# Squares and scales of a second norm taken apart in ScalarE's order, in a three-phase transformer block on eight cores

## The chip, the cores and the metric

The kernel runs on all 8 cores of one Trainium2 chip, two dies of four cores. Each core takes two of the 16 sequences, with no exchange between cores. The metric is the device time in microseconds of the slowest core; lower is better.

## What is computed

The reference is one layer: a gated linear recurrence with a short convolution and a small memory, a SiLU feed-forward block behind a second norm, and then a mixture of experts. What matters here is the first part, cut to its core (the outer layer norm, LN, has no weights):

```python
x0 = LN(x)                                   # 16 x 2048 x 1024, two sequences a core
h = rmsnorm(x0)
local = causal_depthwise_conv(h, conv_w)     # 7 taps
decay = clip(sigmoid(h @ Wdecay), 0.05, 0.95)
gate = sigmoid(h @ Wgate)
state = linear recurrence over time of gate * h with decay
mem = (h @ Wk) @ M.T @ Wmem * mem_scale
mixed = x0 + concat(local, state, mem) @ Wc
h2 = rmsnorm(mixed)                          # the second norm
ff = silu(h2 @ Wg) * (h2 @ Wup) @ Wdown      # second phase
x1 = x + LN(mixed + ff)
out = x1 + LN(experts(LN(x1)) + shared(LN(x1)))   # third phase
```

## The kernel before

**Phases.** Each core works through three phases. The first, up to about 660 us, makes `mixed` and `h2` for 8 blocks (F = 0 to 7) of 512 rows; a block is four tiles of 128 rows (tt = 0 to 3), G = 4 F + tt counts tiles, and a sequence is four blocks. `mixed` goes to `scr_mix` and `h2` to `scr_h` in HBM. The second phase is the feed-forward block, the third the experts. Each engine has its own program, written by hand in order; semaphores tie them together.

**TensorE, block F.** For each of 8 columns of 128 channels it makes two products of 8 matmuls (WdV, then WgV, line 836), and after every second column the convolution (line 818). Then k = h @ Wk (line 846, 16 matmuls), and for each tile 36 combining matmuls (line 869): 16 of `Wc1V,locT`, 4 of `YV,kT`, 16 of `Wc2V,stT`. The first of them waits for `kT` and `locT`. Behind tile 2 it turns the next block's normed rows `hn` (line 767, `turn_x`), then combines tile 3, and goes on to block F + 1. Block 0 has in addition the folding of the memory matrices between k and the combining.

**VectorE, block F.** `decay` for each column c: clip of `dk` (line 1151), gate times h (1152), a scan `cd` (1154), a product (1156), a second scan `st_f` (1161). It begins when both sigmoids of the column are there. Then the row statistics of block F + 1 (1127, 1131), and for each tile the residual `xr` (1192, and 1199 behind the combining matmuls). `block_stats` (1141 to 1144) turns GpSimd's powers into scale and bias `NMSc` of the next rows.

**ScalarE, block F.** The function `scalar_program` is the one that is changed. For each column it makes the sigmoids `dk` (line 1511) and `gt` (1513), copies `locT` (1517) every second column, and scales the state into `stT` (1481). The sigmoid of column c waits for the scan of column c - 2, whose buffer it takes. Then come `kT` (1522), the last two `stT`, four `hn` (1463, `normed(F + 1)`), and the second norm of the tiles. For a tile this is `normed2(G)`: a Square of `xr` with its sum taken into `SQc` (1491), a wait for GpSimd, and an Identity with the scale `R2c` (1493). Tile 0 is done before, tiles 1 to 3 behind the eight `hT` (1472, `take_x(F + 1)`), which hand the turned rows to TensorE.

**GpSimd, block F.** First the weight casts for the second phase (lines 609 and 613, five a block in blocks 1 to 4, four in block 5), then `block_rstd(F + 1)` (629 to 633) and `halo(F + 1)`, then for each tile an addition (647) and a power (649) which makes `R2c`.

**SyncE** stores `mixed` rows as they are ready, loads the rows of block F + 2 into the buffers of `xr` once `h2` of each tile is made, and stores `h2`.

Of the kernel before, what the change touches and what calls it, by code (L numbers as in the profile page):

```python
# [24 lines left out]
TPF = FT // P  # L25
# [5 lines left out]
NT = NSEQ * NTILE  # L31
# [69 lines left out]
def build():  # L101
# [49 lines left out]
    with es:  # L151
# [143 lines left out]
        def bank(b):  # L295
            return pp[b // 2][:, (b % 2) * FT:(b % 2 + 1) * FT]
# [6 lines left out]
        def half(ap, hh):  # L303
            return ap[:, hh * FT:(hh + 1) * FT]
# [1146 lines left out]
        def scalar_program(s):  # L1451
# [5 lines left out]
            def normed(F):  # L1457
                for tt in range(TPF):
                    G = F * TPF + tt
                    w.wait_ge(stats_ready, F + 1)  # L1460
                    if F > 0:
                        w.wait_ge(xT_acc, 4 * F)
                    s.activation(hn[:, tt], xr[:, G % 8], AF.Identity, bias=NMSc[:, G:G + 1],
                                 scale=S1c[:, G:G + 1]).then_inc(hn_ready, 1)

            def take_x(F):
                for c in range(DC):
                    w.wait_ge(xT_acc, 4 * F + c // 2 + 1)
                    w.wait_ge(halo_ready, F + 1)
                    if F > 0:  # L1470
                        w.wait_ge(scan_ready, DC * F)
                    s.activation(hT[:, c, HP:], bankb((2, 3, 0, 1)[c // 2], c % 2), AF.Identity,  # L1472
                                 scale=n1w[:, c:c + 1]).then_inc(hT_ready, 1)

            def scaled_state(F, c):
                N = F * DC + c
                w.wait_ge(scan_ready, N + 1)
                w.wait_ge(consts_in, 16 * 12)
                if F > 0:
                    w.wait_ge(comb_acc, 2 * TPF * F)  # L1480
                s.activation(stT[:, c], st_f[c % 2][:], AF.Identity, scale=sscol[:]).then_inc(st_ready, 1)

            def normed2(G):
                for hh in range(2):
                    w.wait_ge(mixed_ready, 2 * G + hh + 1)
                F, tt = G // TPF, G % TPF
                if F > 0:
                    w.wait_ge(h2_out[tt], 16 * F)
                elif tt == 0:
                    w.wait_ge(Y_acc, 4)  # L1490
                s.activation(h2[:, tt], xr[:, G % 8], AF.Square, accum_out=SQc[:, G:G + 1]).then_inc(sq_ready, 1)
                w.wait_ge(r2_ready, G + 1)
                s.activation(h2[:, tt], xr[:, G % 8], AF.Identity, scale=R2c[:, G:G + 1]).then_inc(h2_ready, 1)

# [9 lines left out]
            for F in range(NB):  # L1504
                for c in range(DC):
                    N = F * DC + c
                    z = c % 2
                    if N >= 2:
                        w.wait_ge(scan_ready, N - 1)
                    w.wait_ge(zz_acc, 2 * N + 1)  # L1510
                    s.activation(dk[z][:, 1:], bank(2 * z), AF.Sigmoid, bias=bd_c[:, c:c + 1]).then_inc(sig_ready, 1)
                    w.wait_ge(zz_acc, 2 * N + 2)
                    s.activation(gt[z][:], bank(2 * z + 1), AF.Sigmoid, bias=bg_c[:, c:c + 1]).then_inc(sig_ready, 1)
                    if z:
                        w.wait_ge(conv_acc, 2 * (N + 1))
                        for r in range(2):
                            s.copy(locT[:, c - 1 + r], bank(4 + r)).then_inc(loc_ready, 1)
                    if c >= 2:
                        scaled_state(F, c - 2)
                for j in range(2):  # L1520
                    w.wait_ge(k_acc, 2 * F + j + 1)
                    s.copy(kT[:, j], bank(j)).then_inc(kT_ready, 1)  # L1522
                scaled_state(F, 6)
                if F == 0:
                    for p in range(4):
                        w.wait_ge(XT_acc, p + 1)
                        s.copy(XT[:, 2 * p:2 * p + 2, :].rearrange("p a b -> p (a b)"),
                               bank((2, 3, 0, 1)[p])).then_inc(XT_ready, 1)
                    for p in range(4):
                        w.wait_ge(Y_acc, p + 1)  # L1530
                        s.activation(half(YV[:, p // 2], p % 2), bank(4 + p), AF.Identity,
                                     scale=mscol[:]).then_inc(Y_ready, 1)
                scaled_state(F, 7)
                if F + 1 < NB:
                    normed(F + 1)
                normed2(F * TPF)
                if F + 1 < NB:
                    take_x(F + 1)
                for tt in range(1, TPF):
                    normed2(F * TPF + tt)  # L1540


            def take_xn(b, c):
# [103 lines left out]
        with nc.Block() as block:  # L1647
            @block.sync
            def _(eng):
                sync_program(eng)  # L1650

            @block.gpsimd
            def _(eng):
                gpsimd_program(eng)

            @block.tensor
            def _(eng):
                tensor_program(eng)

            @block.vector  # L1660
            def _(eng):
                vector_program(eng)

            @block.scalar
            def _(eng):
                scalar_program(eng)
# [54 lines left out]
```

## Time and profile before

| | |
|---|---|
| median of 3 runs | 2632.24 us (2628.56 to 2666.71) |
| the profiled execution | 2616.33 us; span of its slowest core, core 3: 2614.8 us |
| spans of the eight cores | 2598.1 to 2614.8 us |
| TensorE matmul busy | 2457.5 us, 94% of the span |
| VectorE, ScalarE, GpSimd busy | 1100.5, 738.0, 455.1 us |
| chain that ended last, by engine | PE 78%, DVE 7%, DMA 6%, issue 4%, ACT 3% |
| line 1491, Square, with line 1493, Identity, in the first phase | 1057 ns and 1149 ns each |

PE is TensorE, DVE VectorE, ACT ScalarE, POOL GpSimd; SPq is SyncE's queue. PE's clock column is the granted clock as a share of 2.4 GHz. Idle time counts only on the engine that others wait for.

### The profile page before, as it was taken

Reading aid. Unit: us, or ns where it says so; the run is one execution under the profiler, and the core shown is the slowest. Engines: PE = TensorE matmul, PEld = TensorE weight load, DVE = VectorE, ACT = ScalarE, POOL = GpSimd, SP = SyncE. Lnnn points to the kernel's source line nnn. Section 1 sums busy time; section 2 is a strip of 40 time slices with the busy share of each in tenths; the row PEclk is TensorE's granted clock in tenths of the full one; section 3 lists DMA queues with packets and bytes.
Section 4 is the critical chain, followed back from the end, with each engine's and each line's share of the span. In section 5 each row is a group of like instructions: output and inputs, shape, how many; then the busy total and the mean of one; then the engine's idle time right before and its main releaser. Section 6 shows DMA issues by size and latency. Waiting matters only on the chain.

```text
span 2614.8 us, 37693 instructions; the slowest of 8 cores (2598.1 to 2614.8 us)
## 1 busy us (share of the span) xinstructions
PE 2457.5 (94%) x13098; PEld 1133.1 (43%) x13098; DVE 1100.5 (42%) x1773; ACT 738.0 (28%) x1182; POOL 455.1 (17%) x711
## 2 busy tenths in 40 slices
PE   3999999999999999999999999999999899999974
PEld 1444444444444444444444444444444355444421
DVE  3577666676221413315133242441332232145558
ACT  2544545544210111201102011011120344444422
POOL 2011111110100201101102011010110144444423
PEclk9999999999999999999999999999999999999986
DMA  9597987604863795996978978885674744579988
GB/s 188 96 144 132 152 144 146 126 31 136 199 197 145 242 240 194 250 222 209 233 220 245 205 238 218 232 272 214 234 266 178 257 145 158 174 251 303 284 266 296
DMA packets 186372, 528.42 MB, mean 202 GB/s; under 512 B 50631, under 2 KB 94279, under 8 KB 157520
## 3 DMA queue, kind: packets, MB, share of 16 engines
q1 hardware_dynamic: 99328, 355.09, 42.2%
q0 software_dynamic: 85424, 168.69, 31.1%
q8 instruction: 113, 1.85, 0.3%
q10 hardware_dynamic: 1440, 2.24, 0.2%
q14 instruction: 67, 0.55, 0.1%
HBM read 463.41 MB, written 161.48 MB: 239 GB/s over the span
## 4 chain that ended last, share of the span: by engine, by line
PE 78%; DVE 7%; DMA 6%; issue 4%; ACT 3%; SPq 1%; POOL 1%; DVEq 0%; another core or an unknown queue 0%; ACTq 0%; POOLq 0%
PE pp L926 33%; PE pp L947 17%; PE pp L869 10%; PE pp L1060 4%; PE pp L1036 4%; PE pp L836 3%; DVE cd L1154 2%; DVE st_f L1161 2%; PE pp L974 1%; DMA xo<-y 1%; DMA xoL<-y 1%; PE pp L1018 1%; PE pp L767 1%; DMA xs<-scr_xnT 1%; DVE gt L1152 1%
## 5 line engine op out<-in xcount | busy, mean ns | idle before, releaser
L926 PE MATMUL pp<-h2Tin,ring 128*128 128x512 bf16 x4096 | 890.0, 380 | 5.8 <-DVE h2Tin L1238 3.7
L926 PEld LDWEIGHTS pp<-h2Tin,ring 128*128 128x128 bf16 x4096 | 401.0, 98 | 490.3 <-issue 11.6
L1562 ACT ACTIVATE slu<-pp 128x512 f32<-128x512 f32 x256 | 152.9, 597 | 1038.2 <-PE pp L926 1038.2
L947 PE MATMUL pp<-ring,gT 128*128 128x512 bf16 x2048 | 443.4, 379 | 0.0
L1371 DVE TENSOR_TENSOR gT<-slu,pp 128x512 bf16<-128x512 f32 x256 | 176.0, 688 | 556.4 <-PE pp L926 546.7
L947 PEld LDWEIGHTS pp<-ring,gT 128*128 128x128 bf16 x2048 | 199.8, 98 | 239.8
L1385 DVE TENSOR_TENSOR zb<-zb,pp 128x512 f32<-128x512 f32 x64 | 44.0, 688 | 374.4 <-PE pp L947 374.4
L683 POOL TENSOR_SCALAR rz<-mvz 128x1 f32<-128x1 f32 x32 | 7.1, 221 | 910.0 <-DVE mvz L1213 909.9
L1060 PE MATMUL pp<-page,hgT 128*128 x624 | 149.3, 383 | 9.5 <-ACT yev L1605 7.4
L1036 PE MATMUL pp<-page,xgT 128*128 x624 | 150.6, 385 | 0.0
L869 PE MATMUL pp<-Wc1V,locT 128*128 128x512 bf16 x512 | 126.9, 405 | 20.1 <-ACT kT L1522 19.0
L836 PE MATMUL pp<-hT,WdV 128*128 128x512 bf16 x512 | 122.6, 383 | 4.6 <-ACT hT L1472 2.6
L1402 DVE COPY xgT<-pp 128x1024 bf16<-128x1024 bf16 x78 | 53.8, 690 | 165.7 <-PE pp L1018 162.7
L836 PE MATMUL pp<-hT,WgV 128*128 128x512 bf16 x512 | 120.9, 379 | 0.0
L732 POOL DMA_INDIRECT scr_y<-yev,DST x76 | 87.3, 1149 | 191.5 <-ACT yev L1605 165.4
L869 PE MATMUL pp<-Wc2V,stT 128*128 128x512 bf16 x512 | 115.7, 379 | 0.0
L1060 PEld LDWEIGHTS pp<-page,hgT 128*128 128x128 bf16 x624 | 61.5, 99 | 86.4 <-issue 18.6
L1199 DVE SCALAR_TENSOR_TENSOR xr<-pp,NMRc,xr 128x512 f32<-128x512 f32 x64 | 45.1, 746 | 111.5 <-PE pp L869 110.4
L869 PEld LDWEIGHTS pp<-Wc1V,locT 128*128 128x128 bf16 x512 | 51.9, 103 | 89.3 <-issue 38.8
L1036 PEld LDWEIGHTS pp<-page,xgT 128*128 128x128 bf16 x624 | 61.7, 99 | 66.3 <-issue 4.2
L673 POOL DMA_INDIRECT xg<-scr_xn,TOK x78 | 76.5, 981 | 54.4 <-PE pp L1018 33.2
L1605 ACT COPY yev<-pp 128x512 f32<-128x512 f32 x152 | 82.2, 598 | 12.8 <-DMA scr_y<-yev,DST 12.8
(204 smaller groups left out, 2474.4 us busy)
## 6 DMA issues: line engine op xcount, KB each, us to landing
ring<-scr_w SPq DMA_DIRECT2D x192, 1024.0 KB, 7.8
xr<-x SPq DMA_DIRECT2D x32, 512.0 KB, 7.6
scr_mix<-xr SPq DMA_DIRECT2D x32, 512.0 KB, 3.2
zb<-scr_mix POOLq DMA_DIRECT2D x32, 512.0 KB, 13.3
xb<-x POOLq DMA_DIRECT2D x32, 512.0 KB, 9.7
scr_e<-W POOLq DMA_DIRECT2D x16, 1024.0 KB, 58.1
y<-zb POOLq DMA_DIRECT2D x32, 512.0 KB, 6.3
page<-scr_e SPq DMA_DIRECT2D x16, 1024.0 KB, 11.1
```

What stands on the lines that cost most here:

```text
L673: pool.indirect_dma_start(out=xg[n % NXG][:], out_offset=None, in_=scr_xn[s], in_offset=bass.IndirectOffsetOnAxis(ap=TOK[s][:, n % TJ:n % ...
L732: pool.indirect_dma_start(out=scr_y[s], out_offset=bass.IndirectOffsetOnAxis(ap=DST[s][:, n % TJ:n % TJ + 1], axis=0), in_=result(n), in_o ...
L836: i = pe.matmul(bank(b0), wv[:, kc, c * P:(c + 1) * P], hT[:, kc, HP:HP + FT], start=(kc == 0), stop=(kc == DC - 1))
L869: i = pe.matmul(half(pt, hh), lhs, half(rhs, hh), start=(kc == 0), stop=(kc == 17))
L926: i = pe.matmul(bank(2 * (fc % 2) + kind), wv[:, kc, (fc % 4) * P:(fc % 4 + 1) * P], src[:, kc, :], start=(kc == 0), stop=(kc == DC - 1))
L947: i = pe.matmul(bank(4 + tt), gT[:, 8 * q + fc, tt * P:(tt + 1) * P], wv[:, fc, :], start=(q == 0 and fc == 0), stop=(q == 3 and fc == 7))
L1036: i = pe.matmul(bank(1), xgT[n % 2][:, kc, :], page[kc][:, bass.ds(v * H, H)], start=False, stop=(kc == DC - 1))
L1060: i = pe.matmul(half(pp[2], hh), hgT[:, hc, :], page[8 + 2 * hc + hh][:, bass.ds(v * FT, FT)], start=(hc == 0), stop=(hc == 3))
L1371: v.tensor_mul(gT[:, fc, :], slu[fc % 2][:], bank(2 * (fc % 2) + 1)).then_inc(ff_ready, 1)
L1402: v.tensor_copy(xgT[n % 2][:].rearrange("p c n -> p (c n)"), bank(0).bitcast(BF16)).then_inc(xgT_ready, 1)
L1562: s.activation(slu[fc % 2][:], bank(2 * (fc % 2)), AF.Silu).then_inc(silu_ready, 1)
L1605: s.copy(half(result(n), hh), half(pp[2], hh)).then_inc(y_copied, 1)
```

## The change

`normed2` is split into `square(G)` and `scale(G)`, and their calls are put elsewhere in ScalarE's order. The waits of each are the same as before.

```diff
-            def normed2(G):
+            def square(G):
                 for hh in range(2):
                     w.wait_ge(mixed_ready, 2 * G + hh + 1)
...
                 s.activation(h2[:, tt], xr[:, G % 8], AF.Square, accum_out=SQc[:, G:G + 1]).then_inc(sq_ready, 1)
+
+            def scale(G):
+                tt = G % TPF
                 w.wait_ge(r2_ready, G + 1)
                 s.activation(h2[:, tt], xr[:, G % 8], AF.Identity, scale=R2c[:, G:G + 1]).then_inc(h2_ready, 1)
...
                     s.activation(gt[z][:], bank(2 * z + 1), AF.Sigmoid, bias=bg_c[:, c:c + 1]).then_inc(sig_ready, 1)
+                    if F and c == 0:
+                        square(F * TPF - 1)
+                        scale(F * TPF - 1)
                     if z:
...
                 scaled_state(F, 7)
+                square(F * TPF)
                 if F + 1 < NB:
                     normed(F + 1)
-                normed2(F * TPF)
+                scale(F * TPF)
+                square(F * TPF + 1)
                 if F + 1 < NB:
                     take_x(F + 1)
-                for tt in range(1, TPF):
-                    normed2(F * TPF + tt)
+                scale(F * TPF + 1)
+                square(F * TPF + 2)
+                scale(F * TPF + 2)
+            square(NT - 1)
+            scale(NT - 1)
```

The order of ScalarE's instructions at the end of block 0 and the start of block 1, in the kernel before. The rows with `SQc` are squares, those with `R2c` scales, `hn` the next block's normed rows, `hT` the turned rows, `dk` and `gt` the sigmoids of a column:

```order
L1463 ACTIVATE hn<-xr,NMSc,S1c 128x1024 x4
L1491 ACTIVATE h_123,SQc<-xr 128x1024
L1493 ACTIVATE h_123<-xr,R2c 128x1024
L1472 ACTIVATE hT<-pp,n1w 128x512 x8
L1491 ACTIVATE h_123,SQc<-xr 128x1024
L1493 ACTIVATE h_123<-xr,R2c 128x1024
L1491 ACTIVATE h_123,SQc<-xr 128x1024
L1493 ACTIVATE h_123<-xr,R2c 128x1024
L1491 ACTIVATE h_123,SQc<-xr 128x1024
L1493 ACTIVATE h_123<-xr,R2c 128x1024
L1511 ACTIVATE dk_111<-pp,bdcol 128x512
L1513 ACTIVATE gt_113<-pp,bgcol 128x512
```

Behind them stand `dk` and `gt` of column 1 and the two copies to `locT`. The same place in the changed kernel, ScalarE again, up to the sigmoids of column 1:

```order
L1491 ACTIVATE h_123,SQc<-xr 128x1024
L1463 ACTIVATE hn<-xr,NMSc,S1c 128x1024 x4
L1496 ACTIVATE h_123<-xr,R2c 128x1024
L1491 ACTIVATE h_123,SQc<-xr 128x1024
L1472 ACTIVATE hT<-pp,n1w 128x512 x8
L1496 ACTIVATE h_123<-xr,R2c 128x1024
L1491 ACTIVATE h_123,SQc<-xr 128x1024
L1496 ACTIVATE h_123<-xr,R2c 128x1024
L1514 ACTIVATE dk_111<-pp,bdcol 128x512
L1516 ACTIVATE gt_113<-pp,bgcol 128x512
L1491 ACTIVATE h_123,SQc<-xr 128x1024
L1496 ACTIVATE h_123<-xr,R2c 128x1024
```

The first square stands ahead of `hn`, the second ahead of `hT`, and the last pair behind the sigmoids of column 0. On the other engines the order is the same in both kernels; block 7, the last, keeps its pairs one behind the other.

## Rows read from the trace of the kernel before

**Rows 1.** Stretches of core 3, one combine to the next. Columns: stretch, length, busy PE, PEld, DVE, ACT, POOL, clock, DMA.

```profile
171.82:246.87 75.05, 72.76 (x432) 32.91 (x433) 52.18 (x84) 37.97 (x58) 12.11 (x18) 0.98 0.79 135
...
322.29:400.78 78.49, 73.02 (x432) 32.79 (x433) 52.12 (x86) 37.85 (x58) 12.00 (x19) 0.98 0.83 137
...
626.55:662.88 36.33, 32.67 (x144) 14.34 (x145) 17.95 (x29) 9.50 (x13) 3.12 (x8) 0.96 0.60 187
```

**Rows 2.** The same view of core 2, whose clock did not fall there.

```profile
171.69:246.74 75.05, 71.21 (x432) 32.41 (x433) 52.20 (x84) 37.85 (x58) 12.12 (x18) 1.00 0.84 141
```

**Rows 3.** PE in order of time, core 3. Start, length, operation, count, [idle before <-releaser].

```profile
206.37 1.89 PE L836 MATMUL pp<-hT,WdV 128*128 128x512 bf16 x8
...
246.87 5.30 PE L869 MATMUL pp<-Wc1V,locT 128*128 128x512 bf16 x16 [2.29 <-ACT kT L1522]
...
271.86 1.95 PE L767 MATMUL pp<-eye_b,hn 128*128 128x128 bf16 x32
...
281.42 1.89 PE L836 MATMUL pp<-hT,WdV 128*128 128x512 bf16 x8
```

**Rows 4.** ACT in order of time, core 3, at the end of block 2.

```profile
264.49 4.64 ACT L1463 ACTIVATE hn<-xr,NMSc,S1c 128x1024 bf16<-128x1024 f32 x4 [11.01 <-DVE NMSc L1144]
...
272.63 4.73 ACT L1472 ACTIVATE hT<-pp,n1w 128x512 bf16<-128x512 bf16 x8
...
284.03 1.04 ACT L1491 ACTIVATE h<-xr 128x1024 bf16<-128x1024 f32 x1
...
286.36 1.15 ACT L1493 ACTIVATE h<-xr,R2c 128x1024 bf16<-128x1024 f32 x1 [1.19 <-POOL R2c L649]
287.41 0.67 ACT L1511 ACTIVATE dk<-pp,bdcol 128x512 f32<-128x512 f32 x1
287.98 0.68 ACT L1513 ACTIVATE gt<-pp,bgcol 128x512 f32<-128x512 f32 x1
```

**Rows 5.** DVE in order of time, core 3, decay chains of blocks 2 and 3.

```profile
213.71 0.43 DVE L1151 TENSOR_SCALAR dk<-dk 128x512 f32<-128x512 f32 x1 [5.88 <-ACT gt L1513]
...
252.76 0.15 DVE L1164 COPY carC<-st_f 128x1 f32<-128x1 f32 x1
...
288.76 0.43 DVE L1151 TENSOR_SCALAR dk<-dk 128x512 f32<-128x512 f32 x1 [5.88 <-ACT gt L1513]
...
289.89 1.29 DVE L1154 TENSOR_TENSOR_SCAN cd<-dk,carA,zerosF 128x513 f32<-128x513 f32 x1
291.29 0.69 DVE L1156 SCALAR_TENSOR_TENSOR gt<-cd,gt 128x512 f32<-128x512 f32 x1
...
292.15 1.28 DVE L1161 TENSOR_TENSOR_SCAN st_f<-gt,carC,dk 128x512 f32<-128x512 f32 x1
```

**Rows 6.** POOL in order of time, core 3, block 3's casts.

```profile
285.69 0.57 POOL L649 TENSOR_TENSOR R2c<-SQc,neghalf 128x1 f32<-128x1 f32 x1
286.21 0.89 POOL L609 DMA_DIRECT2D scr_w<-Wg  x1
...
338.17 0.83 POOL L609 DMA_DIRECT2D scr_w<-Wg  x1 [48.47 <-issue]
```

**Rows 7.** POOL in order of time, core 1, the same casts.

```profile
286.34 0.89 POOL L609 DMA_DIRECT2D scr_w<-Wg  x1
...
335.28 0.84 POOL L609 DMA_DIRECT2D scr_w<-Wg  x1 [45.45 <-DVE mv L1131]
```

**Rows 8.** All engines in order of time, core 3, at the end of block 3.

```profile
342.51 4.64 ACT L1463 ACTIVATE hn<-xr,NMSc,S1c 128x1024 bf16<-128x1024 f32 x4 [13.75 <-DVE NMSc L1144]
...
348.64 1.27 DVE L1192 SCALAR_TENSOR_TENSOR xr<-xr,R1c,bcb 128x1024 f32<-128x1024 f32 x1
348.73 1.62 POOL L649 TENSOR_TENSOR R2c<-SQc,neghalf 128x1 f32<-128x1 f32 x1
```

**Rows 9.** PE in order of time, core 3, block 0's waits for ScalarE.

```profile
86.77 1.91 PE L791 MATMUL pp<-M_b,WmV 128*128 128x256 bf16 x16 [0.82 <-ACT kT L1522]
...
97.96 3.61 PE L869 MATMUL pp<-Wc1V,locT 128*128 128x512 bf16 x16 [1.13 <-ACT YV L1531]
```

## The prediction

> **What bounds the kernel now.** I read the profile from the outside in: the page's busy shares, then a table of stretches (one row per block of the first phase), then each engine's order of time around one block's end. The page has TensorE busy for 94% of the span, so time can be won only where TensorE stands still or runs slowly. In the stretches [rows 1], each cut from one block's first combining matmul to the next one's, TensorE is busy 72.76 us of 75.05 at a mean clock of 0.98. The rest is one wait of 2.29 us for ScalarE's copy of kT [rows 3]. The clock of 0.98 over 75 us is one fall to 1.2 GHz right behind that wait: 16 combining matmuls take 5.30 us there and 3.61 behind block 0's wait of 1.13 us, where it did not fall [rows 3, 9]. So a block loses 2.29 + 1.68 us, and its bare TensorE work is 75.05 - 3.97 = 71.08 us.
>
> The reader must not take the clock for the cause. Core 2 at clock 1.00 needs 75.05 us too, with a longer wait [rows 2]. TensorE is therefore not what sets the period; a ring through ScalarE and VectorE is. Follow it in rows 4 and 5, with a block starting at its first WdV matmul (206.37, then 281.42, rows 3):
> - VectorE starts the decay chain at 213.71, 7.34 us into the block, when it gets ScalarE's gate sigmoid of column 0; TensorE had both products, 16 matmuls of 3.61 us together [rows 9], ready at 209.98, so ScalarE was late;
> - eight columns take until 252.9, 4.9 us each, against 4.3 us on TensorE; statistics and GpSimd's powers follow, and `hn` starts at 264.49, 50.78 us after the chain's start [rows 4, 5];
> - four `hn` (4.64 us), then square and scale of tile 0 until 272.63, then hT, then three square/scale pairs, each with a wait for GpSimd's power inside (square at 284.03, scale at 286.36), then the next sigmoid at 287.41 [rows 4]: no idle time but those waits. VectorE restarts at 288.76, 75.05 us after 213.71.
>
> **The change, part by part.** No instruction is added or removed. ScalarE has the sigmoid of the next block right behind an Identity without a gap that a table load would need [rows 4], so a square between sigmoids costs its own time only.
>
> *Square 0 ahead of `hn`.* It needs the tile's residual, which VectorE makes before `hn` can start; ScalarE idles 11.01 us before `hn` [rows 4]. Cost nothing; if that cover were gone it is 1.05 us on `hn`. Scale 0 then finds its power ready, and square 1 stands before hT: hT can start 2.2 us after `hn` instead of 3.5.
>
> *Pair 3 behind the first two sigmoids.* Offsets from a block's start B: both products are ready at +3.62, gate sigmoid 0 starts at about +3.72 (0.1 us for the signal, as between a power's end at 286.26 and its scale at 286.36, rows 4 and 6) and VectorE starts 0.78 us later (287.98 to 288.76) at +4.50 instead of +7.34. Pairs 1 and 2 end by about B + 0.4: TensorE turns the rows 9.56 us before B (271.86 to 281.42), hT follows after 0.8 us and takes 4.6, and the pairs add scale 1.05, square 1.05, wait 1.3 and scale 1.05. So they lie under the last 9.56 us of TensorE's block.
> Square 3 starts at +3.72 + 0.57 = +4.29, its scale 2.33 later at +6.62, sigmoids of column 1 at +7.67 and +8.24, and VectorE could take column 1 at +9.02. It wants it at 4.50 + 4.9 = +9.4. Uncovered cost: nothing.
>
> *What that order meets.* The two GpSimd instructions of power 3 used to run while VectorE was idle. Now they start at +5.6, while VectorE is in the decay chain: scan from +5.63, two-input product from +7.03 to +7.72, second scan from +7.9 to +9.2 (offsets of rows 5). The trace has no such overlap with a scan. The nearest is in rows 8: a power that takes 0.57 us [rows 6] took 1.62 when a VectorE instruction with two SBUF inputs started 0.09 us before it. Bounds: nothing; or GpSimd gets in behind the scan and the product, at +7.8 (scale 3 at +8.5, column 1 ready at +10.9, so the chain slips 1.5 us); or only behind the second scan, at +9.3 (slip 3.0). I take 1.5, since the row shows one blocked instruction to last until its blocker ends.
> The rule for this is in the Trainium skill, SBUF — State Buffer, "Who interferes with whom": a VectorE instruction with two SBUF inputs and a GpSimd instruction that reads SBUF exclude each other, and the later one waits for the whole of the other. By the row alone, with one blocker, the slip would be under 1 us; by that rule each of the three in turn can do it, up to the 3.0 us. Rows 8 agree with it for an elementwise instruction; no row here has a scan.
>
> *What comes next on the path.* From the chain's start to the combining matmuls took 246.87 - 213.71 = 33.16 us, so VectorE's side now allows them at B + 4.50 + 33.16 = +37.7. TensorE ends its k matmuls at +38.21 (206.37 to 246.87 - 2.29) and then waits at least 0.82 us for the second copy, as block 0 did with ScalarE in time [rows 9]: +39.03. The first 1.35 us of a slip are thus free, and 1.5 cost 0.15: a wait of 0.95 us. Waits of 0.82 and 1.13 in block 0 left the clock up, so the 1.68 go as well. `hn` is done at 4.50 + 1.5 + 50.78 + 4.64 = +61.4; TensorE turns rows at 39.2 + 23.3 = +62.5. The new period is 71.08 + 0.95 = 72.0 us, set by TensorE.
>
> *Where it is given back: block 3.* GpSimd issues the weight casts of a block behind power 3, so they come later: R2c ended 4.84 us into the block (285.69 + 0.57 - 281.42), now about +8.4. In the block from 281.42 four casts go out and the fifth is held from 289.7 to 338.17 [rows 6]; the statistics' powers stand behind it, and `hn` starts at 342.51, 4.34 us after the release [rows 8]. First cast to release is 51.96 us on core 3 and 48.94 on core 1 [rows 6, 7]. The new block 3: release at 8.4 + 52.0 = +60.4, `hn` done 4.34 + 4.64 later at +69.4, TensorE ready for it at +62.4: a new wait of 7.0 us, and 1.7 for the clock behind it. Any lateness of power 3 thus counts there in full.
>
> **Sum, on core 3, the slowest.** From block 0's combine (97.96, rows 9) to block 7's (626.55, rows 1) are seven periods, 528.59 us. After: 7 x 72.0 + 8.7 = 512.7, that is 15.9 less. The last stretch (36.33 us at clock 0.96, rows 1) loses its fall of the clock, 1.4 us. Its later wait at the phase's end stays. Together 17.3 us. The second and third phases wait on loads and on nothing of this order, so they shift whole. The profiled execution's own time is 2616.33 us, hence 2599.0; the median of the three runs stands at 2632.24, 15.9 higher, and it is the one that a new median will be held against: 2632.24 - 17.3 = 2614.9, said as 2615.
>
> **The rivals.**
> - *The casts hardly hold `hn`.* If the queue drains sooner because less of SP's traffic meets it, or power 3 isn't held up, block 3's 8.7 us shrink towards nothing: 7 x 72.0 = 504.0, 24.6 + 1.4 less, 2606. For it: core 1 already drains 3 us faster [rows 7]. Against: the drain is four transfers of fixed size, and 7 us must go.
> - *The clock still falls.* Each wait of 0.95 us would cost 1.68 again, and it is TensorE that now sets the period: 7 x 1.68 + 1.4 = 13.2 back, 2628. For it: all of core 3's waits of this kind had it. Against: those were over 2 us, and block 0's three short ones had none.
> - *GpSimd is shut out for long, the slower side.* With the slip of 3.0 the wait is 0.82 + 1.65 = 2.47 us, the clock falls as it does now, and the period is 71.08 + 2.47 + 1.68 = 75.2: nothing is won in a block, 0 to 1 loses the 1.3 us by which it was shorter (171.82 - 97.96 = 73.86), and block 3 takes about 82 against 78.49 [rows 1]: 6 x 75.2 + 82.2 = 533.4, 4.8 more, 2637. It decides from a slip of about 2.8 us on.
> - *No effect.* If something that I take for covered holds the ring (SP's stores, the row loads), 2632. Core 2's rows speak against it.
>
> **How the numbers follow.** The forecast (slip 0 to 2, block 3 losing 5 to 10 us) has 0.58 and gives 2609 to 2621. Casts hardly holding: 0.13. Clock: 0.13. Shut out: 0.08. No effect: 0.08. The range from 2602 to 2632 holds the first three and the edge of no effect, and leaves the slower one out. About 2% (53 us) is what a measurement of this kernel tells from no change; no case reaches it, so within 2% has 0.96, and 0.02 stay on each side.
>
> **What the changed profile would show.** Right: TensorE's wait for kT under 1.3 us in blocks 1 to 7 with 16 combining matmuls at 3.6 us behind it; starts of that group 72 us apart; VectorE's first decay 4.5 us into a block; a wait of TensorE for `hn` of 5 to 8 us at the end of block 3, and that stretch near 80 us. Wrong: power 3 starting behind VectorE's second scan (+9.3) and the sigmoids of column 1 after +10.5; 5.3 us combining groups behind short waits; `hn` late in a block other than 3; the second phase not starting about 17 us earlier.

## The result, and the profile after

| | before | changed |
|---|---|---|
| median | 2628.56 us (5 runs) | 2613.49 us (5 runs) |
| ratio changed to before | | 0.9929, 95% interval 0.9904 to 0.9953 |
| the profiled execution | 2616.33 us | 2613.49 us |
| span of core 3, the slowest in both | 2614.8 us | 2611.9 us |
| core 3: from block 0's combine to phase two | 564.92 us | 549.42 us |

One run of the changed kernel (3062.11 us) had one die at a granted clock of 0.81; the ratios, and the medians of the experiments below, leave such runs out. The change makes the kernel 0.7% faster: within 2%, as given a chance of 0.96, and 1.5 us under the predicted 2615. The profiled execution of the kernel before was faster than each of its five other runs, so the profiled pair differs by only 2.8 us.

The stretches of core 3 in the changed kernel, from one block's combine to the next (length; busy PE, PEld, DVE, ACT, POOL; clock; DMA share and GB/s), which answer to [rows 1]:

```profile
100.77:172.67 71.90, 71.08 (x432) 32.48 (x433) 41.45 (x64) 37.84 (x58) 11.08 (x18) 1.00 0.56 107
172.67:244.57 71.90, 71.08 (x432) 32.48 (x433) 52.25 (x84) 38.72 (x59) 11.47 (x17) 1.00 0.85 143
...
316.48:399.58 83.10, 73.70 (x432) 34.22 (x433) 52.43 (x87) 38.69 (x59) 11.71 (x19) 0.94 0.81 127
...
615.29:649.96 34.67, 31.24 (x144) 13.99 (x144) 17.35 (x29) 9.49 (x13) 3.04 (x7) 1.00 0.79 210
```

A block takes 71.90 us instead of 75.05, its TensorE work 71.08 at full clock. Block 3's stretch is the exception, 83.10 against 78.49. The last row ends with the last combining matmuls; phase two begins at 650.19, so the stretch that answers to the 36.33 us before is 34.90. TensorE in order of time on core 3:

```profile
205.53 1.89 PE L836 MATMUL pp<-hT,WdV 128*128 128x512 bf16 x8
...
348.53 3.57 PE L767 MATMUL pp<-eye_b,hn 128*128 128x128 bf16 x32 [8.58 <-ACT hn L1463]
351.90 4.49 PE L869 MATMUL pp<-Wc1V,locT 128*128 128x512 bf16 x16
...
615.29 3.61 PE L869 MATMUL pp<-Wc1V,locT 128*128 128x512 bf16 x16 [0.82 <-ACT kT L1528]
```

The last row stands for all waits for `kT` behind block 0: on each of the 8 cores they are 0.82 us and the clock stays up. The second row is the price: TensorE waits 8.58 us for `hn` (3.86 to 9.64 over the cores), and then transposes and combines with the clock down for a while, 3.57 and 4.49 us against 1.95 and 3.61 at full clock.

The start of block 3, from 277.44 us, on ScalarE, VectorE and GpSimd, the place of [rows 4 to 6]:

```profile
281.15 0.69 ACT L1516 ACTIVATE gt<-pp,bgcol 128x512 f32<-128x512 f32 x1 [1.04 <-PE pp L836]
281.74 1.05 ACT L1491 ACTIVATE h<-xr 128x1024 bf16<-128x1024 f32 x1
...
284.82 1.15 ACT L1496 ACTIVATE h<-xr,R2c 128x1024 bf16<-128x1024 f32 x1 [1.94 <-POOL R2c L649]
```

```profile
281.95 0.43 DVE L1151 TENSOR_SCALAR dk<-dk 128x512 f32<-128x512 f32 x1 [3.04 <-ACT gt L1516]
...
283.08 1.29 DVE L1154 TENSOR_TENSOR_SCAN cd<-dk,carA,zerosF 128x513 f32<-128x513 f32 x1
284.48 0.69 DVE L1156 SCALAR_TENSOR_TENSOR gt<-cd,gt 128x512 f32<-128x512 f32 x1
...
287.23 0.43 DVE L1151 TENSOR_SCALAR dk<-dk 128x512 f32<-128x512 f32 x1 [0.35 <-ACT gt L1516]
```

```profile
283.40 1.32 POOL L649 TENSOR_TENSOR R2c<-SQc,neghalf 128x1 f32<-128x1 f32 x1
284.68 0.89 POOL L609 DMA_DIRECT2D scr_w<-Wg  x1
...
339.30 0.83 POOL L609 DMA_DIRECT2D scr_w<-Wg  x1 [51.13 <-issue]
340.20 0.23 POOL L629 TENSOR_SCALAR ve<-mv 128x4 f32<-128x4 f32 x1
```

Three readings. The chain starts 281.95 - 277.44 = 4.51 us into the block (it was 7.34). Power 3 takes 1.32 us instead of 0.57 and ends 0.35 us behind the scan that began before it; column 1 comes 0.35 us late. And the fifth cast is held until 339.30, with the statistics' powers behind it. In block 2 the third cast was held too, for 28.86 us, but only until 243.40, ahead of the next statistics, and TensorE had no wait for `hn` there: a held cast costs only where it reaches them.

### The profile page after: what moved, and what is told of

The parts are those of the page before. It is cut to its first block, busy times and chain, and to the rows that moved or that the text cites. A ratio compares the mean times of both kernels' runs of the same rounds, so it can differ in the third digit from the quotient of the medians.

```text
span 2611.9 us, 37693 instructions; the slowest of 8 cores (2583.4 to 2611.9 us)
## 1 busy us (share of the span) xinstructions
PE 2452.4 (94%) x13098; PEld 1133.2 (43%) x13098; DVE 1101.2 (42%) x1773; ACT 742.6 (28%) x1182; POOL 455.6 (17%) x711
## 4 chain that ended last, share of the span: by engine, by line
PE 83%; DMA 6%; issue 5%; DVE 3%; ACT 1%; POOL 1%; SPq 1%; DVEq 0%; POOLq 0%; ACTq 0%
PE pp L926 33%; PE pp L947 17%; PE pp L869 9%; PE pp L836 8%; PE pp L1060 4%; PE pp L1036 4%; DMA scr_y<-yev,DST 2%; PE pp L818 2%; PE pp L974 2%; PE pp L767 1%; DMA xo<-y 1%; PE pp L1018 1%; SPq L433 1%; PE pp L1009 1%; PE pp L846 1%
## 5 line engine op out<-in xcount | busy, mean ns | idle before, releaser
L869 PE MATMUL pp<-Wc1V,locT 128*128 128x512 bf16 x512 | 116.6, 381 | 6.8 <-ACT kT L1528 5.8
L1622 ACT COPY hgT<-pp 128x512 bf16<-128x512 bf16 x78 | 45.7, 586 | 139.9 <-PE pp L1048 137.1
```

The lines of the kernel that those rows point to most:

```text
L869: i = pe.matmul(half(pt, hh), lhs, half(rhs, hh), start=(kc == 0), stop=(kc == 17))
```

## The experiments

All are edits of the changed kernel unless said otherwise. Totals are compared between runs on one chip where there are such runs: casts 4 then 6, the last pair put back, only the last pair moved and square 3 before the gate's sigmoid ran on one; the two repeated measurements on a second; the others on a third.

**Casts 4 then 6.**

```diff
-                    for r in range((F - 1) * 5, min(F * 5, NCH)):
+                    ends = (0, 5, 10, 14, 20, 24, 24, 24)
+                    for r in range(ends[F - 1], ends[F]):
```

> The changed kernel with one edit: GpSimd issues 4 weight casts in block 3 and 6 in block 4, instead of 5 and 5, so that the cast that was held until the four before it had landed is issued a block later, behind the statistics' powers. Theory (GpSimd's held fifth cast is the only thing that lengthens block 3): TensorE's wait for hn at the end of block 3, 8.58 us on core 3, falls under 1 us, the clock stays up there, and the stretch from combine to combine goes from 83.1 to 71.9 us; the whole is 8 to 11 us shorter than the changed kernel, about 2603. Rival (the DMA traffic of the casts itself slows loads or stores that hn needs): the stretch stays at 78 or more and the total within 2 us of the changed kernel.

Measured: 2594.76 us median, ratio to before 0.9853 (0.9797 to 0.9910). On all 8 cores all seven periods are 71.90 or 71.91 us and nothing waits for `hn`. The total is below the expected 2603, but the changed kernel was timed on another chip. Core 3, stretches of blocks 2 and 3 (cut 0.1 us apart), and in block 3 GpSimd's first instruction behind the fourth cast and TensorE's transposes:

```profile
241.98:313.88 71.90, 71.08 (x432) 32.49 (x432) 51.92 (x83) 38.72 (x58) 14.59 (x20) 1.00 0.99 151
313.98:385.88 71.90, 71.08 (x432) 32.49 (x433) 52.40 (x87) 38.84 (x59) 13.69 (x19) 1.00 0.78 133
```

```profile
325.45 1.11 POOL L629 TENSOR_SCALAR ve<-mv 128x4 f32<-128x4 f32 x1 [39.77 <-DVE mv L1132]
```

```profile
337.29 1.95 PE L768 MATMUL pp<-eye_b,hn 128*128 128x128 bf16 x32
```

The first four casts of block 3 go out as before, at the same place in the block; only the instruction that was held is gone from ahead of the powers, which now wait for VectorE's statistics alone. The rival, that the traffic itself slows the block, falls. To have both on one chip, the two were timed again:

> The changed kernel as it is, to be timed on the same chip as the next one. Theory: its periods outside block 3 are 71.9 us again on every core, block 3's stretch scatters between 74 and 83 us from core to core with the time the four casts take, and the total is 2605 to 2614 us.

> Casts 4 then 6 again, on the same chip as the changed kernel. Theory: 8 to 11 us less than it (its slowest core loses most to the held cast), with no core waiting for hn. Rival: the first measurement's difference came from another chip, and the two lie within 3 us.

Measured: changed kernel 2604.04 us median, ratio 0.9933 (0.9917 to 0.9950); casts 4 then 6 2598.70 us, ratio 0.9914 (0.9895 to 0.9932). So 5 us where 8 to 11 were expected, between the theory and its rival, and the two intervals overlap. Against the three variants below that keep the fifth cast in block 3, on the first chip, casts 4 then 6 were 8.5 to 10.5 us faster. The latest core of each profile begins phase two here (changed kernel, then casts 4 then 6):

```profile
647.69 70.61 PE L926 MATMUL pp<-h2Tin,ring 128*128 128x512 bf16 x314 [3.66 <-DVE h2Tin L1238]
```

```profile
638.50 69.23 PE L927 MATMUL pp<-h2Tin,ring 128*128 128x512 bf16 x320 [3.65 <-DVE h2Tin L1239]
```

The 9 us are there at that point, and gone at the end: the two profiled executions took 2597.70 and 2597.77 us. What the later phases do with them is taken up below. Block 3's stretch scattered in the changed kernel from 72.89 to 82.99 us over the cores, where 74 to 83 were expected.

**The last pair put back.**

```diff
-                    if F and c == 0:
-                        square(F * TPF - 1)
-                        scale(F * TPF - 1)
...
+                square(F * TPF + 3)
+                scale(F * TPF + 3)
-            square(NT - 1)
-            scale(NT - 1)
```

> The changed kernel with the last pair put back ahead of the next block's sigmoids; the lifted squares 0 and 1 stay. Theory (1.35 us of lateness of the decay chain are free): square 3 starts at +1.55 behind the last residual, its scale ends at +4.9, gate sigmoid 0 starts at +5.5 and the chain at +6.3 against +4.5; TensorE waits for kT 1.2 us instead of 0.82, the clock stays up, period 72.3. In block 3 the casts go out at about +3.9 instead of +7.3, so the wait for hn is 3.4 us shorter, and the total is within 2 us of the changed kernel. Rival (moving the last pair is what wins the time): periods of 74 to 75 us with 5.3 us combining groups, total near the kernel before, 15 us more than the changed kernel.

Measured: 2604.60 us median, ratio 0.9892 (0.9797 to 0.9988). Core 3, blocks 1 to 3, and the combine that ends the first of them:

```profile
170.41:242.80 72.39, 71.08 (x432) 32.52 (x433) 52.20 (x84) 38.26 (x58) 12.86 (x18) 1.00 0.84 141
242.80:315.55 72.75, 71.08 (x433) 32.47 (x434) 52.15 (x84) 38.28 (x58) 12.35 (x17) 1.00 0.96 150
315.55:389.97 74.42, 71.24 (x432) 32.41 (x433) 52.12 (x86) 38.27 (x58) 10.97 (x19) 1.00 0.83 145
```

```profile
242.80 3.61 PE L869 MATMUL pp<-Wc1V,locT 128*128 128x512 bf16 x16 [1.31 <-ACT kT L1525]
```

Over the 8 cores the waits for `kT` are 1.29 to 1.74 us, and the clock stays up behind each. The theory holds, the rival falls: moving the last pair is worth 0.5 to 0.9 us a block, not 3. Putting squares 0 and 1 where ScalarE stood idle and where a power's wait can be covered already brings the period to within 0.5 to 0.9 us of the 71.90. The wait for `hn` was 0.62 to 5.85 us, on the mean of the cores 3.3 less than in the changed kernel's first profile, as expected, but only 1.3 less than in its second.

**Only the last pair moved.**

```diff
-                square(F * TPF)
                 if F + 1 < NB:
                     normed(F + 1)
+                square(F * TPF)
                 scale(F * TPF)
-                square(F * TPF + 1)
                 if F + 1 < NB:
                     take_x(F + 1)
+                square(F * TPF + 1)
                 scale(F * TPF + 1)
```

> The changed kernel with squares 0 and 1 put back (square and scale 0 behind hn, square 1 behind hT); only the last pair is moved. Theory: hT starts 0.8 us later than TensorE allows, pairs 1 and 2 end at about +3.2 of the next block, gate sigmoid 0 still starts at +3.75; period 71.9, wait for kT 0.82, total within 1.5 us of the changed kernel. Rival (the lifted squares shorten the ring and are needed): the chain starts 1.3 us or more later than +4.5 and the period is 72.5 to 73.2, the total 4 to 9 us more.

Measured: 2605.29 us median, ratio 0.9896 (0.9820 to 0.9973); periods outside block 3 are 71.90 us and waits for `kT` 0.82 us, but for two waits of one core (0.91 and 1.59). As the theory has it. Either half of the change alone is enough for most (squares 0 and 1) or all (the last pair) of what it takes off the period.

**Square 3 before the gate's sigmoid.**

```diff
+                    if F and c == 0:
+                        square(F * TPF - 1)
                     w.wait_ge(zz_acc, 2 * N + 2)
...
                     if F and c == 0:
-                        square(F * TPF - 1)
                         scale(F * TPF - 1)
```

> The changed kernel with square 3 moved one place ahead, between the two sigmoids of column 0, its scale staying behind them. Its power then runs before VectorE's first scan. Theory (the power of 1.32 us was held by the scan, and its end sets when the casts go out): the power takes 0.57 us and ends at about +4.9 instead of +7.3, the chain of column 1 starts without the 0.35 us wait; period unchanged at 71.9, since TensorE sets it; block 3's casts go out 2.4 us earlier and its wait for hn is 2.4 us shorter; total 2 to 3 us less than the changed kernel. Rival (the square delays gate sigmoid 0 and so the chain by its own 1.05 us, or the length of the power has another cause): the power stays at 1.3 us, or the chain starts at +5.5; total the same or more.

Measured: 2603.26 us median, ratio 0.9882 (0.9818 to 0.9947). GpSimd's power and VectorE's two decays at the start of block 2 on core 3:

```profile
207.35 0.73 POOL L649 TENSOR_TENSOR R2c<-SQc,neghalf 128x1 f32<-128x1 f32 x1
207.87 0.89 POOL L609 DMA_DIRECT2D scr_w<-Wup  x1
```

```profile
207.62 0.43 DVE L1151 TENSOR_SCALAR dk<-dk 128x512 f32<-128x512 f32 x1 [3.05 <-ACT gt L1518]
...
208.75 1.29 DVE L1154 TENSOR_TENSOR_SCAN cd<-dk,carA,zerosF 128x513 f32<-128x513 f32 x1
...
212.50 0.43 DVE L1151 TENSOR_SCALAR dk<-dk 128x512 f32<-128x512 f32 x1
```

The power now ends before the scan and takes 0.73 us (0.57 expected), not 1.32, and column 1 follows without a wait. That part of the theory is shown. The worth in time isn't: 1.3 to 2 us against the two variants above lies within the scatter, since the wait for `hn` ran from none to 9.68 us over the cores. With the casts moved as well:

> The changed kernel with casts 4 then 6 and with square 3 between the two sigmoids of column 0. Theory (an earlier power is worth something only through the casts that stand behind it in GpSimd's queue): no more than with the casts alone, all periods 71.9 us, total 2593 to 2597. Rival (the shorter power also helps on ScalarE or VectorE): 2 us or more less than with the casts alone.

Measured: 2594.14 us median, ratio 0.9901 (0.9875 to 0.9928), all periods 71.90 or 71.91 us. No gain in the periods over the casts alone, as expected of an engine that is off the path; the casts alone were not timed on this chip, so a difference of 2 us in the total can't be told.

**A longer lateness, on purpose.** With casts 4 then 6, so that nothing waits for `hn`.

```diff
-            def square(G):
+            def square(G, extra=0):
...
+                for _ in range(extra):
+                    own.step(s.activation(h2[:, tt], xr[:, G % 8], AF.Square))
+                    own.sync()
...
-                        square(F * TPF - 1)
+                        square(F * TPF - 1, 2)
```

> Casts 4 then 6, and two superfluous Squares of the same tile ahead of square 3, each waited for: about 2.4 us more between the sigmoids of columns 0 and 1. They change no result. Theory (the first 1.35 us of lateness of the chain are free, all further lateness goes one to one into TensorE's wait for kT): slip 2.0 to 2.7 us, a wait of 1.5 to 2.2 us, period 72.6 to 73.3 with the clock up. Rival (no free part, or the wait is set elsewhere): the period grows by the full 2.4 us, or not at all.

> The same with three superfluous Squares, about 3.6 us. Theory: slip 3.2 us, a wait for kT of about 2.7 us, and behind waits of that length the granted clock falls on most cores as in the kernel before, so 16 combining matmuls take 5.3 us; since TensorE now sets the period, that is paid in full: 71.08 + 2.7 + 1.68 = 75.5 us. Rival (the fall of the clock is absorbed, as it was before): period 73.8 us whatever the clock.

Measured with two: one run, 2619.18 us. On core 1 the chain of column 1 slips 2.65 us (VectorE idle 2.60), and the wait for `kT` is 2.10 us in most blocks (2.73 in block 3, 2.46 in the last). Two of core 1's combines, the first with the clock down behind its wait, the second with the clock up:

```profile
471.60 5.30 PE L870 MATMUL pp<-Wc1V,locT 128*128 128x512 bf16 x16 [2.10 <-ACT kT L1532]
546.47 3.61 PE L870 MATMUL pp<-Wc1V,locT 128*128 128x512 bf16 x16 [2.10 <-ACT kT L1532]
```

The free part is confirmed: 0.82 + 2.65 - 1.35 = 2.12 was to be expected. The clock was not: it was to stay up, and it fell behind 49 of the 56 waits for `kT`. Periods are 73.18 us where the clock stayed up and 74.87 where it fell: the fall costs its 1.69 us in full once TensorE sets the period.

With three, one run of 2616.19 us, the wait was 2.12 to 2.49 but for one of 2.68, not 2.7, and the periods 73.6 to 75.9 us. The slip was 3.10 us on core 1 (3.2 expected): the third Square adds only 0.45 of its 1.15 us, since power 3 no longer runs into a scan (0.57 us on core 3, where it took 1.28 with two). ScalarE's scale waits for it, core 3, with two and then with three:

```profile
213.43 1.15 ACT L1500 ACTIVATE h<-xr,R2c 128x1024 bf16<-128x1024 f32 x1 [1.90 <-POOL R2c L650]
```

```profile
214.63 1.15 ACT L1500 ACTIVATE h<-xr,R2c 128x1024 bf16<-128x1024 f32 x1 [1.19 <-POOL R2c L650]
```

By the sum above a slip of 3.10 gives 2.57. The rest of the miss shows on TensorE, here on core 5:

```profile
213.42 1.89 PE L837 MATMUL pp<-hT,WgV 128*128 128x512 bf16 x8
215.56 1.89 PE L837 MATMUL pp<-hT,WdV 128*128 128x512 bf16 x8 [0.26 <-ACT gt L1520]
...
243.80 3.61 PE L870 MATMUL pp<-Wc1V,locT 128*128 128x512 bf16 x16 [2.13 <-ACT kT L1532]
```

Now TensorE waits for the sigmoids of column 1 as well, at column 3, and starts 2.14 us after the group before instead of 1.73. Those 0.41 us make its own work later, and the wait for `kT` shorter by as much: 2.16.

**The kernel before, with casts 4 then 6.**

> The kernel before, with only the casts issued as 4 in block 3 and 6 in block 4. Theory (two separate limits: the ring of ScalarE and VectorE holds every block at 75.05 to 75.4 us, and the held cast adds its part in block 3 only): the stretch of block 3 falls from 78.5 to about 75.3 us, all others stay, TensorE's waits for kT stay at 2.3 to 3.5 us, the total is 3 us less than before. Rival (the casts are worth the same in either kernel): 8 us or more less, as in the changed kernel.

Measured: 2619.83 us median, ratio 1.0019 (0.9981 to 1.0057). Block 3's stretch on core 3 is 75.24 us instead of 78.49, as expected, and the waits for `kT` stay at 2.3 to 3.8 us. In the total nothing is seen; 3 us (0.9989) lie inside the interval, so this neither confirms nor refutes that figure. The 8 us of the rival are excluded. On the same chip the changed order with these casts and square 3 ahead of the gate took 2594.14 us: with no held cast in either, the new order is worth 25.7 us, close to the 24.6 + 1.4 that the prediction has for it without block 3's loss.

## Why the prediction was right, and where not

**The ring, not the clock, sets the period: right.** The period came to 71.90 us with only the last pair moved and to 72.4 to 72.8 with only squares 0 and 1 moved, and the kernel before kept 75 us with the clock up. The extra squares show the mechanism from the other side: with lateness beyond 1.35 us put back, the wait and the fall of the clock came back.

**The new wait for `kT`: predicted 0.95 us, measured 0.82.** The term that was mis-sized is the slip of the chain, 1.5 us predicted and 0.35 measured. I let GpSimd stand behind the scan and also behind the product that follows. Power 3 began inside the scan and ended 0.35 us behind it; the product did not hold it. The Trainium skill's rule (SBUF — State Buffer, "Who interferes with whom") agrees so far as the scan goes: the later instruction waited for the earlier one's end. That each further instruction blocks it again, as the prediction read the rule, did not happen here. With the 1.35 us free, the error cost nothing in six of seven periods.

**Block 3: predicted 8.7 us, measured 11.2 (83.10 - 71.90) on core 3.** The place, the mechanism and the sign of the loss were right: the held cast, the powers behind it, a wait for `hn`. Two terms were off. The four casts took 54.6 us from the first issue to the release (284.68 to 339.30) and not the 52.0 taken over from before, so the wait was 8.58 us and not 7.0, although power 3 ended 1.1 us sooner than assumed. And the fall of the clock cost 2.5 us, not 1.7: it covered the transposes (1.6 us more) and half of a combining group (0.9). Moving one instruction took the whole of it away. How near 7.0 us the wait came is in part luck: the fifth cast was held 46.4 to 52.2 us over the cores of this profile and 43.4 to 52.0 in the second, and the wait ran from 0.83 to 9.64 us over both.

**The sum: predicted 17.3 us less, measured 15.5 on core 3 up to phase two** (564.92 - 549.42). The wait for `kT` was put 0.1 us too high in seven blocks and block 3's loss 2.5 us too low: 17.3 + 0.7 - 2.5 = 15.5. By the clock of the whole kernel phase two begins 12.7 us earlier on core 3, not the 17 that was to be seen, as this core also reached block 0's combine 2.81 us later (100.77 against 97.96); on the mean of the cores it begins 15.1 us earlier. For the profiled execution the prediction had 2599.0 us, and it took 2613.49, 14.5 more: 1.8 us of the miss are the sum's, 2.8 the later start and 9.8 the later phases. That the median came within 1.5 us of 2615 is luck in part, as 15.9 us had been added for the distance of the profiled execution from the median. The fall of the medians is the better measure: 15.1 us here and 16.8 in the repeated measurement (2620.85 to 2604.04), against 17.3.

**"The second and third phases shift whole": not borne out by the profiled pair.** From the start of phase two to the end, core 3 took 1951.9 us before and 1961.7 after; the mean over the cores is 1943.1 before, 1954.1 after, and 1943.8 when the changed kernel was profiled again. The medians nevertheless moved by 15 us. Some of the difference is TensorE's wait for weights in phase two (0.4 to 3.0 us before, 1.1 to 6.9 after, none to 3.0 when run again). No run shows that an earlier start as such lengthens these phases. Over all twelve profiles the mean of the cores lies between 1943.1 and 1954.1 us, and it does not follow the start: the kernel before with casts 4 then 6 begins phase two at 660.3 on the mean and takes 1948.9, and the three profiles that begin at 636 take 1950.2, 1946.7 and 1949.0. One profile against another therefore tells nothing of a gain in the total under some 10 us. What sets this scatter is open.

**The rivals.** "The clock still falls" was excluded at waits of 0.82 us, and by the variant up to 1.74. "GpSimd is shut out for long" did not happen, but the superfluous squares show what it would have cost: periods of 74.9 to 75.5 us. "The casts hardly hold `hn`" was false for every core of the first profile (3.86 us at least), true for one core of the second (0.83), and became true of all with one edit. "No effect" is excluded by the periods and by the ratio's interval.

## What to carry to other kernels

Where two engines form a ring from block to block, compare the ring's period with the bare work of the engine that you take for the bound; the ring's excess is all that can be won, and here two different edits each took out most or all of it. Work out how much lateness is free before spending effort on order. And when blocks get shorter, look for waits of fixed length, such as a queue that must drain, that stand ahead of small instructions on the path: they grow by what was won, and here by 2.4 us more, as the casts also went out later in the block. Moving one transfer behind those instructions took that wait away on every core. Its total, 2594.8 and 2598.7 us in two measurements, is the lower one on both chips, though beside the changed kernel itself only by 5 us with overlapping intervals.

## What was not expected of the hardware

The length of a wait alone does not say whether the clock falls behind it. In the first phase no wait of up to 1.95 us had a fall behind it. At one and the same wait of 2.10 us on core 1, with two superfluous squares, the clock fell in three blocks and stayed up in one. In the kernel before it stayed up on core 2 behind four waits of 2.77 to 3.81 us. Two waits of core 1 there:

```profile
397.14 3.61 PE L869 MATMUL pp<-Wc1V,locT 128*128 128x512 bf16 x16 [3.49 <-ACT kT L1522]
471.85 6.42 PE L869 MATMUL pp<-Wc1V,locT 128*128 128x512 bf16 x16 [3.49 <-ACT kT L1522]
```

So the prediction was right that short waits leave the clock up, but a wait of over 2 us does not always bring it down. Nor is the price one figure: mostly 1.7 us, and 2.8 in the second row. Behind the waits for `hn` of 3.86 to 9.64 us it was 1.4 to 2.7 us (the stretch less the wait and 71.90), not in the order of their lengths: 2.7 behind 7.81, 2.1 behind 9.64.

A power of GpSimd that began inside VectorE's scan was held only until that scan's end: 1.32 us instead of 0.57, ending 0.35 us behind the scan, though the product had begun by then.
